# Bias rows folded by transfers and GpSimd instead of matmuls with ones, and two splits placed elsewhere in VectorE's order

### What does this kernel compute?

```python
# x: (8, 256, 1024); itok: one adapter of 8 for each batch
def cond(x, weight, bias, lora_a, lora_b, scaling, adapter_id):
    base = jnp.einsum('bsi,oi->bso', x, weight) + bias
    low = jnp.einsum('bsi,bri->bsr', x, lora_a[adapter_id])
    delta = jnp.einsum('bsr,bor->bso', low, lora_b[adapter_id])
    return base + scaling[adapter_id][:, None, None] * delta

def ffn(x, gate_w, base_w, base_b, lora_A, lora_B):      # 8 experts, 2 per token, rank 16
    weights, selected = jax.lax.top_k(jnp.einsum('bsd,ed->bse', x, gate_w), 2)
    weights = softmax(weights)
    result = jnp.einsum('bsd,od->bso', x, base_w) + base_b
    w_full = jnp.sum(one_hot(selected, 8) * weights[..., None], axis=2)
    low = jnp.einsum('bsd,erd->ebsr', x, lora_A)
    return result + 2.0 * jnp.einsum('ebsr,eor,bse->bso', low, lora_B, w_full)

return x + ffn(cond(x, ...), ...)
```

### Which lines change?

The bias rows are no longer summed to one by TensorE. A transfer brings rows 64 to 127 of `bsum` beside rows 0 to 63, GpSimd adds them, a second transfer and add leave 32 rows, GpSimd splits these, and two transfers put the high and the low parts into 32 rows each of `c_st`. The token stack has ones for those 64 rows, so `c_st` and `stack` grow from 97 to 128 rows. The buffer of the transfers is the head of `tmp`, so ScalarE's copy for tile 6 waits for the second add. On VectorE one pair of bias terms and the index clamp go behind the third row tile's split and the first tile's, and the first token stack's split goes ahead of the last three right sums (`odd_tile_sums(7)`); on ScalarE its high part goes ahead of the left sum S3.

```diff
@@ -60,8 +60,10 @@
 
 STACK_P = (HI, HI, LO)
 LC_ROWS = len(STACK_P) * R
-ONE_ROWS = (64, 96)
-STACK = ONE_ROWS[-1] + 1
+
+BROWS = 32
+BIAS_ROWS = (64, 96)
+STACK = BIAS_ROWS[-1] + BROWS
 T_BANK, W_BANK = 6, 7
 ROUTE_STEPS = 13
 
@@ -168,6 +170,8 @@
         raw_of_s = [A11, A21, A22, A12]
         rank1, rank2, gap, ex, half, w1, w2 = (mx[:, n:n + 1] for n in range(7))
         t1, b12, t2, t3, t4 = (tmp[:, n, :] for n in range(5))
+
+        folding = tmp[:].rearrange("p n w -> p (n w)")[:, 0:W]
 
         p_dram = nc.dram_tensor("p_dram", [2, P, W], F32).ap()
         b_dram = nc.dram_tensor("b_dram", [P, B, P], F32).ap()
...
@@ -366,6 +370,9 @@
             load_row_tile(5, rows_of(6))
             load_x(0)
             load_row_tile(6, rows_of(7))
+            sp.wait_ge(s_tg, 4 * (NJ - 1))
+            sp.wait_ge(s_bacc, NB * 2 * KT)
+            sp.dma_start(folding[0:2 * BROWS, :], bsum[2 * BROWS:4 * BROWS, :]).then_inc(s_moved, 16)
             sp.wait_ge(s_zero, 1)
             sp.wait_ge(s_free, NB * QP + NB)
             load_c(lambda part: as_f32(p_hl[0:R, part, :]))
@@ -375,6 +382,12 @@
             sp.dma_start(wc_raw[:, 0:SIDE], lbf[:, 0:SIDE]).then_inc(s_lbf, 16)
             sp.dma_start(wc_raw[:, n2], lbf[:, OUT0 + HALF:D]).then_inc(s_lbf, 16)
             sp.dma_start(wc_raw[:, wide1], lbf[:, SIDE:OUT0 + HALF]).then_inc(s_lbf, 16)
+
+            sp.wait_ge(s_fold, 1)
+            sp.dma_start(folding[0:BROWS, :], bsum[BROWS:2 * BROWS, :]).then_inc(s_moved, 16)
+            sp.wait_ge(s_bparts, 2)
+            for part, row in zip((HI, LO), BIAS_ROWS):
+                sp.dma_start(as_f32(c_st[row:row + BROWS, :]), as_f32(p_hl[0:BROWS, part, :])).then_inc(s_brows, 16)
 
             def bring_back(operand):
                 sp.dma_start(as_f32(back[:, BACK[operand], :]).rearrange("p (j w) -> p j w", j=SPILLED),
@@ -442,9 +455,9 @@
             pool.affine_select(out=ident[:], in_=ident[:], compare_op=ALU.not_equal, fill=1.0, base=0,
                                pattern=[[-1, P]], channel_multiplier=1).then_inc(s_ident, 1)
             pool.wait_ge(s_ident, 1)
-            step(pool.memset(as_f32(c_st[LC_ROWS // 32 * 32:ONE_ROWS[0], :]), 0.0))
+            step(pool.memset(as_f32(c_st[LC_ROWS // 32 * 32:BIAS_ROWS[0], :]), 0.0))
             step(pool.memset(as_f32(s_tok[:]), 0.0))
-            pool.memset(as_f32(s_tok[:, ONE_ROWS[0]:STACK:ONE_ROWS[1] - ONE_ROWS[0]]), 1.0).then_inc(s_zero, 1)
+            pool.memset(as_f32(s_tok[:, BIAS_ROWS[0]:STACK]), 1.0).then_inc(s_zero, 1)
 
             def right_sum_parts(n, j, raw, operand):
 
@@ -496,12 +509,16 @@
             step(ins)
             lora_a_slot(0)
 
-            pool.wait_ge(s_bacc, NB * 2 * KT)
+            for n, rows in enumerate((2 * BROWS, BROWS)):
+                pool.wait_ge(s_moved, 16 * (n + 1))
+                pool.tensor_tensor(bsum[0:rows, :], bsum[0:rows, :], folding[0:rows, :], ALU.add).then_inc(s_fold, 1)
+            pool.wait_ge(s_fold, 2)
             pool.wait_ge(s_pst, 32)
             pool.wait_ge(s_c, 16 * len(STACK_P))
-            pool.tensor_copy(p_hl[:, HI, :], bsum[:]).then_inc(s_bparts, 1)
+            high, low = (p_hl[0:BROWS, part, :] for part in (HI, LO))
+            pool.tensor_copy(high, bsum[0:BROWS, :]).then_inc(s_bparts, 1)
             pool.wait_ge(s_bparts, 1)
-            pool.tensor_tensor(p_hl[:, LO, :], bsum[:], as_f32(p_hl[:, HI, :]), ALU.subtract).then_inc(s_bparts, 1)
+            pool.tensor_tensor(low, bsum[0:BROWS, :], as_f32(high), ALU.subtract).then_inc(s_bparts, 1)
             first_sum_parts(3)
             left_sums(0)
             other_sums_parts(3)
@@ -566,6 +583,8 @@
                 wait_for_block(mt, 2)
                 if j:
                     act.wait_ge(s_t, 4 * j)
+                if j == NJ - 1:
+                    act.wait_ge(s_fold, 2)
                 act.activation(b12, block_sums(Q[mt], 2), ACT.Copy).then_inc(s_ghi, 1)
 
             def tile_high(mt):
@@ -577,13 +596,6 @@
                     operand_high(mt, 1, B21)
                     operand_high(mt, 2, B22)
 
-            def bias_high(b):
-
-                lo, hi = BLOCKS[b]
-                act.wait_ge(s_bias, b + 1)
-                rows = slice(ONE_ROWS[0], STACK)
-                split_high(act, c_st[rows, lo:hi], ps[T_BANK + b % 2][rows, 0:hi - lo]).then_inc(s_bhi, 1)
-
             def p_high(b):
                 lo, hi = BLOCKS[b]
                 act.wait_ge(s_blk, NB * QP + b + 1)
...
@@ -612,20 +630,13 @@
             tile_high(6)
             row_tile_high(7, 1)
             g_block_high(7)
-            bias_high(0)
-            bias_high(1)
             operand_high(7, 1, B21)
-            bias_high(2)
             act.wait_ge(s_clo, MT - 1)
             left_sum_high(0, S2)
             operand_high(7, 2, B22)
+            act.wait_ge(s_zero, 1)
+            token_stack_high(0)
             left_sum_high(0, S3)
-
-            def token_stack_high(t):
-
-                act.wait_ge(s_first, t + 1)
-                src = ps[CONV_BANK[t % 2]][:, 0:R].unsqueeze(1).to_broadcast([P, 2, R])
-                split_high(act, s_tok[:, R:3 * R].rearrange("p (m r) -> p m r", r=R), src).then_inc(s_thi, 1)
 
             def copy_stack(t):
                 act.wait_ge(s_tr, t + 1)
@@ -648,8 +659,6 @@
                 places = o_sb[:, h, :].rearrange("p (n w) -> p n w", n=2)[:, :, 0:SIDE]
                 act.activation(places, conv_out(h).rearrange("p (n w) -> p n w", n=2), ACT.Copy).then_inc(s_co, 1)
 
-            act.wait_ge(s_zero, 1)
-            token_stack_high(0)
             left_sum_high(0, S1)
             act.wait_ge(s_bparts, 2)
             left_sum_high(0, S4)
@@ -733,16 +742,16 @@
                               wf_moving[b][:, HI, k, :]).then_inc(s_wlo, 1)
                 if k == 1:
                     dve.wait_ge(s_biases, 32)
-                if k:
+                if 0 < k < KT - 1:
                     bias_terms(k - 1, early, EARLY * (k - 1), first=(k == 1))
 
-
-            dve.wait_ge(s_idx, 16)
-            dve.tensor_scalar(idx[0:1, 1, :], idx[0:1, 0, :], 0.0, float(E), ALU.is_lt, ALU.mult).then_inc(s_clamp, 1)
-            dve.wait_ge(s_clamp, 1)
-            dve.tensor_tensor(idx[0:1, 2, :], idx[0:1, 0, :], idx[0:1, 1, :], ALU.add).then_inc(s_clamp, 1)
-            dve.wait_ge(s_clamp, 2)
-            dve.tensor_scalar(idx[0:1, 3, :], idx[0:1, 2, :], 0.0, float(E - 1), ALU.max, ALU.min).then_inc(s_clamp, 1)
+            def clamp_indices():
+                dve.wait_ge(s_idx, 16)
+                dve.tensor_scalar(idx[0:1, 1, :], idx[0:1, 0, :], 0.0, float(E), ALU.is_lt, ALU.mult).then_inc(s_clamp, 1)
+                dve.wait_ge(s_clamp, 1)
+                dve.tensor_tensor(idx[0:1, 2, :], idx[0:1, 0, :], idx[0:1, 1, :], ALU.add).then_inc(s_clamp, 1)
+                dve.wait_ge(s_clamp, 2)
+                dve.tensor_scalar(idx[0:1, 3, :], idx[0:1, 2, :], 0.0, float(E - 1), ALU.max, ALU.min).then_inc(s_clamp, 1)
 
             def row_tile_low(n, h):
                 dve.wait_ge(s_chi, n + 1)
@@ -805,9 +814,12 @@
                 if h == 0:
                     dve.wait_ge(s_ident, 1)
                 tile_low(h)
+                if h == 0:
+                    clamp_indices()
 
             dve.wait_ge(s_wlo, (1 + NB) * KT)
-            bias_terms(KT - 1, early, EARLY * (KT - 1))
+            for k in range(KT - 2, KT):
+                bias_terms(k, early, EARLY * k)
             dve.wait_ge(s_bacc, EARLY * KT)
             for n, k in enumerate(range(KT - 2, KT)):
                 bias_terms(k, late, EARLY * KT + len(late) * n, first=(n == 0))
...
@@ -837,6 +843,10 @@
                 dve.wait_ge(s_shi, 4 * b + n + 1)
                 high, low = (s_hl[n][:, part, :, :] for part in (HI, LO))
                 split_low(dve, low, quadrants[raw_of_s[n]], high).then_inc(s_slo, 1)
+
+            def token_stack_low(t):
+                dve.wait_ge(s_thi, t + 1)
+                split_low(dve, s_tok[:, 0:R], ps[CONV_BANK[t % 2]][:, 0:R], s_tok[:, R:2 * R]).then_inc(s_tlo, 1)
 
             bias_terms(4, late, EARLY * KT + len(late) * 6)
             bias_terms(5, late, EARLY * KT + len(late) * 7)
@@ -848,17 +858,13 @@
             even_tile_low(6)
             row_tile_low(7, 1)
             g_block_low(7)
-            bias_low(0)
-            bias_low(1)
             operand_low(7, 1, B21)
-            bias_low(2)
             left_sum_low(0, S2)
             operand_low(7, 2, B22)
+            dve.wait_ge(s_const, 1)
+            dve.wait_ge(s_zero, 1)
+            token_stack_low(0)
             odd_tile_sums(7)
-
-            def token_stack_low(t):
-                dve.wait_ge(s_thi, t + 1)
-                split_low(dve, s_tok[:, 0:R], ps[CONV_BANK[t % 2]][:, 0:R], s_tok[:, R:2 * R]).then_inc(s_tlo, 1)
 
             def routing(t):
 
...
@@ -999,26 +1002,10 @@
                                         start=(k == 0 and n == 0), stop=(k == KT - 1 and n == 2))
```

(37 more changed lines are left out.)

### Where does the old version spend its time?

How to read it: one execution, slowest core, us unless ns; L and a number is a source line. 1 busy time by engine, 2 the same in 40 slices (tenths; PEclk the granted TensorE clock), 3 DMA queues, 4 the chain that set the end, 5 groups by cost and what they waited for, 6 DMA issues and landing times.

```text
span 345.7 us, 5151 instructions
## 1 busy us (share of the span) xinstructions
PE 340.1 (98%) x1896; PEld 311.0 (90%) x1896; DVE 219.3 (63%) x569; ACT 100.4 (29%) x230; POOL 96.4 (28%) x101
## 2 busy tenths in 40 slices
PE   8998999999999999999999999999999999999995
PEld 7998999999999999899899899899889989989984
DVE  4987898965964287638456555673763753845722
ACT  5545104042053231513312323321421331341110
POOL 3001522721957561500500410230050050050000
PEclk9999999999999999999999999999999999999999
DMA  7951676174161398160141033034034016012002
GB/s 248 286 200 62 220 279 234 63 292 163 61 178 49 139 417 324 61 206 4 61 134 76 30 122 118 3 117 154 1 111 159 0 69 201 1 63 87 0 31 93
DMA packets 20733, 44.21 MB, mean 128 GB/s; under 512 B 4579, under 2 KB 12003, under 8 KB 20452
## 3 DMA queue, kind: packets, MB, share of 16 engines
q1 hardware_dynamic: 20274, 43.72, 36.2%
q10 hardware_dynamic: 434, 0.16, 0.2%
HBM read 27.54 MB, written 16.64 MB: 128 GB/s over the span
## 4 chain that ended last, share of the span: by engine, by line
PE 90%; DVE 4%; DMA 3%; SPq 1%; ACT 1%; issue 0%; DVEq 0%
PE ps L1077 40%; PE ps L998 26%; PE ps L1030 14%; PE ps L1058 6%; DMA wf_raw<-wf 3%; PE ps L1042 2%; DVE wf_hl L253 2%; DVE bsum L717 1%; DVE wc_hl L253 1%; PE ps L1054 1%; ACT wf_hl L250 0%; SPq L294 0%; SPq L299 0%; PE ps L1039 0%; PE ps L1007 0%
## 5 line engine op out<-in xcount | busy, mean ns | idle before, releaser
L998 PE MATMUL ps<-wf_hl,wc_hl 128*128 128x456 f32 (+1 forms) x504 | 89.4, 339 | 1.0 <-DVE g L253 1.0
L998 PEld LDWEIGHTS ps<-wf_hl,wc_hl 128*128 128x128 f32 x504 | 82.6, 188 | 7.7 <-issue 1.4
L1030 PE MATMUL ps<-g,x 128*128 128x264 f32 x384 | 49.8, 285 | 0.0
L1030 PEld LDWEIGHTS ps<-g,x 128*128 128x128 f32 x384 | 48.7, 188 | 0.7
L1077 PE MATMUL ps<-back,s 128*128 128x456 f32 x192 | 45.1, 370 | 0.0
L1077 PEld LDWEIGHTS ps<-back,s 128*128 128x128 f32 x192 | 35.6, 188 | 4.5
L717 DVE SCALAR_TENSOR_TENSOR bsum<-wf_hl,bc,bsum 128x456 f32<-128x456 f32 (+1 forms) x48 | 35.6, 787 | 0.5 <-DVE tmp L793 0.2
L1077 PE MATMUL ps<-back,x 128*128 128x456 f32 x144 | 33.8, 370 | 0.0
L479 POOL TENSOR_TENSOR x_raw<-x_raw 128x512 f32<-128x512 f32 x8 | 10.3, 1291 | 77.0 <-DVE x L253 77.0
L250 ACT ACTIVATE s<-x_raw 128x512 fp32r<-128x512 f32 x32 | 19.2, 628 | 40.6 <-POOL x_raw L483 21.1
L1077 PEld LDWEIGHTS ps<-back,x 128*128 128x128 f32 x144 | 26.5, 188 | 2.6
(11 more groups left out here) (103 smaller groups left out, 447.4 us busy)
## 6 DMA issues: line engine op xcount, KB each, us to landing
x_raw<-xT SPq DMA_DIRECT2D x8, 1024.0 KB, 5.4
back<-t_dram SPq DMA_DIRECT2D x7, 912.0 KB, 8.4
t_dram<-stg SPq DMA_DIRECT2D x2, 2280.0 KB, 7.6
out<-o_sb SPq DMA_DIRECT2D x16, 256.0 KB, 2.1
out<-o_sb SPq DMA_DIRECT2D x16, 228.0 KB, 2.0
wc_raw<-wc SPq DMA_DIRECT2D x6, 512.0 KB, 3.5
wf_raw<-wf SPq DMA_DIRECT2D x5, 580.0 KB, 5.2
t_dram<-stg SPq DMA_DIRECT2D x2, 912.0 KB, 4.4
```

The lines of the kernel that those rows point to most:

```text
L998: ins = pe.matmul(block_sums(q, b), wc_hl[q % 2][:, a, k * P:(k + 1) * P], wf_moving[b][:, m, k, :], start=(k == 0 and n == 0), stop=(k == ...
L1030: ins = pe.matmul(ps[CONV_BANK[h]][:, 0:CW], x[:, 2 * h + i % 2, a, i // 2, :], g[:, m, i, :], start=(i == 0 and n == 0), stop=False, skip ...
```

### How long did it take before?

| | before |
|---|---|
| median of three | 346.78 us (346.69 to 347.7) |
| profiled execution's own time | 347.62 us |
| its span | 345.7 us |
| TensorE (PE) busy | 340.1 us, 98% |
| VectorE (DVE) busy | 219.3 us, 63% |
| ScalarE (ACT) busy | 100.4 us, 29% |
| GpSimd (POOL) busy | 96.4 us, 28% |
| granted TensorE clock | 0.999 |

### Did it help?

The kernel needs nearly the same time, 0.31% more.

| | before | after |
|---|---|---|
| median of 22 runs | 347.09 us (346.24 to 349.11) | 347.95 us (347.11 to 349.82) |
| ratio to before | | 1.0031, 95% interval 1.0017 to 1.0045 |
| profiled execution's own time | 347.62 us | 349.19 us |
| its span | 345.7 us | 347.4 us |
| its mean granted TensorE clock | 0.999 | 0.995 |

What follows compares the result with a forecast made beforehand. TensorE, busy 98% of the span, was taken as the bound; gains of 1.0 and 1.05 us made 2.05 us, a 2 us wait left 0.35 to 0.4 us, giving 346.4 us, range 345.3 to 347.0 us.

Steps and rivals of the forecast that it cites:

- The matmuls with ones that summed the bias rows are gone: On TensorE's chain before the first token block: bias products with ones took 0.64 and 0.41 us; removing them gains 1.05 us.
- TensorE's wait of 1.03 us at the start closes: Before the third row tile: VectorE's bias pair and index clamp move behind its split, so TensorE's idle closes, gaining 1.0 us.
- The right sums' new place returns most of the gain: At the second token's split: 1.86 us of right sums come first; TensorE waits 2 us, leaving 0.35 to 0.4 us.
- The fold delays GpSimd's left sums, but within slack: Before the first stack product: transfers and two GpSimd adds finish well ahead, delaying GpSimd's left sums only within slack.
- Nothing behind the wait is tighter than before: Behind the second token's split: no later place becomes tighter, so 0.35 to 0.4 us of the gain stays.
- strongest way to the other side: At the token block: only one gain arrives, right sums still cost 1.86 us, about 347.5 us; slower by over 0.3%, 0.10.

### Why was the prediction wrong?

The forecast was 346.4 us, 0.4 us faster, with a range up to 347.0 us; measured were 347.95 us against 347.09 us, 0.3% slower. Of the distance between 346.4 and 347.95 us, 0.3 us is the starting point: the forecast counted from a median of three (346.78 us), and 22 runs gave 347.09 us.

The main cause is a wait of 1.82 us and what it sets off. The change puts VectorE's three last right sums behind the first token's split. From the end of the first block, which TensorE itself delivers, the split, 1.9 us of right sums and 3.6 us of left splits follow one another before the second token's split, and TensorE waits 1.82 us for that. The wait takes back what TensorE had gained, and in 10 of 22 runs the mean granted clock is 0.995; in the profile of one of them it stands at half, 1.2 GHz, for some 3 us behind the wait. That costs 1.9 us by the two groups' medians (349.4 against 347.5 us). The kernel before, with four needless VectorE operations put in so that TensorE waits 1.8 us at this place, showed the same: three of its four runs had the lower clock and took 350.33 to 351.16 us, one kept it and took 348.51 us. With the right sums put back in front of the first token's split in the changed kernel, the clock fell in none of six runs and the time was 347.14 us against 347.12 us before. And with GpSimd's left sums made earlier but VectorE's order kept as changed, the wait was 1.8 us still, and the clock fell in four of seven runs.

Point by point:

- The matmuls with ones that summed the bias rows are gone, 1.05 us. Right. From the start of the third row tile to the first token block TensorE took 88.92 us (30.59 to 119.51) against 89.96 us (31.50 to 121.46), 1.04 us less.
- TensorE's wait of 1.03 us at the start closes, 1.0 us. Right between the two profiled executions, in both of which the last weights came late (ScalarE starts on them at 25.32 and 25.46 us), and not shown as a term of the median. In two other executions with the start as it was before, ScalarE started on these weights at 24.18 and 23.90 us and TensorE did not wait for the third row tile at all. They started it at 30.64 and 31.08 us, against 30.59 us with the change. So the term is near 1 us in some runs and 0 to 0.5 us in others, and it was taken whole from a single trace.
- The right sums' new place returns most of the gain, as TensorE waits until about 128.5 us. Right in kind and nearly in size: 2 us of wait forecast, 1.82 us found, until 128.84 us. The 0.3 us that it ended later are what should have stayed: the second token's stack was transposed at 128.84 us, and in the profile before its weight load started at 128.87 us. The 0.29 us of wait counted there are of that weight load; the matmul itself had no wait.
- The fold delays GpSimd's left sums, but within slack. Wrong. VectorE's split of the left sum S2 moved from 118.2 to 120.4 us and took 1.16 in place of 0.69 us, and of VectorE's idle time between it and the first token's split only 0.62 us was left, a wait for ScalarE. With the right sums in front and the left sums late, TensorE still waited 1.3 us. Only with both moved was that wait gone.
- Nothing behind the wait is tighter than before. This held only because the wait kept TensorE back. When it was taken away, the expert products of the second tile waited 1.4 us for a split that stands behind those of the next batch's x, whose transfer lands at 138 us. With these splits moved behind as well, the kernel took 345.92 us against 346.84 us before.

Two steps failed. The first is the 1.0 us for the wait at the start, counted whole. The 12 runs at full clock, in which nothing is lost to the clock, have a median of 347.5 us, 0.4 us above the kernel before and outside the forecast range. With 1.04 us gained at the bias products and 1.82 us of wait, that leaves about 0.4 us for the start (an estimate). It fits that the changed kernel with only its start put back as it was had a median of 347.9 us in its four runs at full clock, 0.4 us more. How often the kernel before has the wait at the start is not on record. The second step is that a wait was taken to cost only its own length: in 10 of 22 runs the lower clock behind it cost 1.9 us more, which moves the median from 347.5 to 347.95 us. The forecast's strongest way to the other side (only one gain reaches the token block, 347.5 us) has the time of the runs at full clock; it was given 0.10.

The Trainium skill, "TensorE: Matmul & The Clock Gate", Part 1, says that an activity monitor sets the clock of the array by how busy it has been lately, and that the point at which the clock rises varies between runs of one kernel. The traces agree with the first as far as they go: no fall in the profile before, where no matmul waits for the second split, and a mean clock of 0.995 in 10 of 22 runs of the kernel with a wait of 1.82 us. Of the rise at a kernel's start no run here shows anything. Why one run falls and the next does not, with the same wait, no run here shows.

### What carries over to other kernels?

When TensorE is bound and its clock is full, a wait near 2 us can cost twice its length, as here in about half of the runs. Before work is put behind a small operation that TensorE waits for next, follow the whole chain from that operation to the one after it, and see whether it starts at something TensorE delivers: such a wait does not shrink when TensorE gets there earlier. A wait that hangs on when a transfer lands is read from several runs, not from one trace, and a gain in front of a batch's transfer is worth only what the next split behind that transfer lets through.

### What was not expected of the hardware?

- The clock did not fall during the wait but after its end, while TensorE was busy. In the changed kernel the wait ended at 128.84 us, and the granted clock was 1.00 up to 130.0 us, 0.62 in the window to 131.0 us, 0.50 up to 133.0 us, and 1.00 again from 134.0 us. In the changed kernel with its start put back as it was, the wait ended at 129.30 us, and the clock was 0.55 from 130.0 to 131.0 us and 0.50 up to 133.0 us. By these shares (an estimate) it fell about 1.4 us after the wait in the one and 0.8 us after it in the other.
- The same wait of 1.8 us left the clock alone in 12 of 22 runs of the changed kernel, in four of six with its start put back, in three of seven with the left sums made early and in one of four of the kernel before with the wait put in. A wait of 1.3 us at the first token's stack (six runs) and one of 1.4 us at the expert products (four runs) never brought 0.995. These waits are shorter and stand in other places; which of the two spares the clock was not tried. The length of each wait is known from one trace of each kernel.
- VectorE's three left splits of 512 columns took 3.3 to 3.6 us in this place in all eight traces, while GpSimd worked and transfers ran at some 420 GB/s; the group's mean in the changed kernel is 752 ns for one, 2.3 us for three. Which of the two slows them was not tried.
